# End of a convolution and local-attention kernel: maxima in one row, one block row of P on VectorE, transpose between placements, unread products ahead of the last values

**Profiler page.** How to read it: one execution, slowest core, us unless ns; L and a number is a source line. 1 busy time by engine, 2 the same in 40 slices (tenths; PEclk the granted TensorE clock), 3 DMA queues, 4 the chain that set the end, 5 groups by cost and what they waited for, 6 DMA issues and landing times.

```text
span 399.8 us, 10521 instructions
## 1 busy us (share of the span) xinstructions
PE 385.9 (97%) x3680; PEld 362.4 (91%) x3680; DVE 339.9 (85%) x922; ACT 320.4 (80%) x713; POOL 174.5 (44%) x154
## 2 busy tenths in 40 slices
PE   6999798999999999999999999999999999999994
PEld 4999697999999999999999999999999999999784
DVE  5999989888878988888888988888898888886875
ACT  6544579889797979979797988979797997978882
POOL 6737263635425263543516363552526354230110
PEclk9999999999999999999999999999999999999996
DMA  7320302004050220405031130504022030301003
GB/s 245 156 68 2 119 2 89 33 0 174 2 167 8 71 102 0 171 0 171 0 123 48 30 140 0 171 0 167 4 61 110 0 105 2 107 0 54 3 28 131
DMA packets 11513, 28.58 MB, mean 71 GB/s; under 512 B 2400, under 2 KB 3296, under 8 KB 11488
## 3 DMA queue, kind: packets, MB, share of 16 engines
q1 hardware_dynamic: 10640, 28.20, 20.6%
q10 hardware_dynamic: 848, 0.05, 0.1%
HBM read 19.86 MB, written 8.39 MB: 71 GB/s over the span
## 4 chain that ended last, share of the span: by engine, by line
PE 78%; DVE 11%; ACT 4%; issue 3%; POOL 1%; ACTq 1%; DVEq 0%; POOLq 0%
PE m_ps L464 43%; PE s_ps L542 9%; PE work L474 9%; PE work L516 6%; PE s_ps L525 5%; DVE t L855 3%; PE s_ps L508 2%; PE s_ps L511 2%; PE s_ps L509 2%; ACT pt L724 1%; DVE ab L847 1%; PE m_ps L542 1%; ACT L684 1%; DVE s_ps L897 1%; POOL hid_lo L1197 1%
## 5 line engine op out<-in xcount | busy, mean ns | idle before, releaser
L464 PE MATMUL m_ps<-thi,whi 128*128 128x248 f32 (+1 forms) x576 | 163.9, 285 | 0.6 <-DVE y L968 0.5
L464 PE MATMUL m_ps<-thi,wlo 128*128 128x248 f32 (+1 forms) x576 | 160.5, 279 | 0.0
L464 PE MATMUL m_ps<-tlo,whi 128*128 128x248 f32 (+1 forms) x576 | 159.2, 276 | 0.0
L464 PEld LDWEIGHTS m_ps<-thi,whi 128*128 128x128 f32 x576 | 108.2, 188 | 3.8 <-DVE y L968 0.7
L464 PEld LDWEIGHTS m_ps<-tlo,whi 128*128 128x128 f32 x576 | 109.0, 189 | 0.6
L464 PEld LDWEIGHTS m_ps<-thi,wlo 128*128 128x128 f32 x576 | 108.2, 188 | 0.0
L1197 POOL TENSOR_TENSOR hid_lo<-hid,hid_hi 128x1024 fp32r<-128x1024 f32 x30 | 72.5, 2415 | 22.3 <-ACT hid_hi L674 21.1
L724 ACT COPY pt<-ptc 32x256 f32<-32x256 f32 (+3 forms) x189 | 74.3, 393 | 5.0 <-DVE ptc L1021 0.4
L1174 POOL TENSOR_TENSOR fc<-xp 128x512 f32<-128x512 f32 x16 | 21.4, 1334 | 111.3 <-DVE tlo L862 109.3
L664 ACT ACTIVATE hid<-y,b1eff 128x1024 f32<-128x1024 f32 x31 | 35.7, 1151 | 37.4 <-DVE y L968 22.9
L738 ACT ACTIVATE p_sb<-p_sb,negmax 128x101 f32<-128x101 f32 x128 | 46.8, 369 | 7.3 <-DVE negmax L1002 7.2
(11 more groups left out here) (139 smaller groups left out, 775.8 us busy)
## 6 DMA issues: line engine op xcount, KB each, us to landing
xp<-x_planes SPq DMA_DIRECT2D x16, 640.0 KB, 5.5
xr<-x_rows SPq DMA_DIRECT2D x16, 512.0 KB, 4.1
out<-o_sb SPq DMA_DIRECT2D x28, 256.0 KB, 4.1
out<-y SPq DMA_DIRECT2D x3, 256.0 KB, 2.2
w1T<-w SPq DMA_DIRECT2D x1, 384.0 KB, 3.1
out<-y SPq DMA_DIRECT2D x2, 128.0 KB, 1.9
w2T<-w SPq DMA_DIRECT2D x1, 128.0 KB, 4.4
wqk_in<-w_qk SPq DMA_DIRECT2D x1, 128.0 KB, 4.4
```

Of the source, the lines that this page charges most:

```text
L464: last = pe.matmul(m_ps[:, b, col + first:col + end], a[:, j, dy, half * P:(half + 1) * P], c[:, par, T_PLACE[j], first + by:end + by], st ...
```

**Old kernel.**

| | us |
|---|---|
| median of 3 runs (lowest to highest) | 400.92 (400.87 to 401.61) |
| the profiled execution's own time | 401.61 |
| its span in the profile, first to last instruction | 399.8 |
| TensorE busy | 385.9 (97%) |
| VectorE busy | 339.9 (85%) |
| ScalarE busy | 320.4 (80%) |
| GpSimd busy | 174.5 (44%) |
| mean granted TensorE clock | 0.992 of full speed |

**Reference program.**

```python
# per image, B=16, 32x32 pixels, C=128 channels, float32
perceived = depthwise_conv3x3(x, w_perc) + b_perc        # 3 filters per channel: 384 maps
hid = gelu(einsum('bphw,dp->bdhw', perceived, w_up1) + b_up1)   # 256 maps
h = x + einsum('bdhw,cd->bchw', hid, w_up2) + b_up2
q, k, v = split(einsum('bhwc,dc->bhwd', h, w_qkv) + b_qkv)
scores = stack([(q * shift(pad(k), dy, dx)).sum(-1) for dy, dx in 3x3]) / sqrt(C)
w = softmax(scores)                                       # 9 keys, zero padded borders
out = h + sum_i w[i] * shift(pad(v), dy_i, dx_i)
```

**Patch.** It touches only the end of the program.

- VectorE takes the maxima of both groups one behind the other; the copies of V's second and third part out of PSUM, which stood in front of each group's maxima, come behind them, with the addition of image 13's second half between them.
- Block row 2 of image 14's P is placed by VectorE (`place(0, 2)`) and no longer by ScalarE; the waits on the two placement semaphores move from 9 and 3 to 6 and 6.
- For image 15, both reciprocals of the row sums stand ahead of the first transpose, and the second transpose stands between VectorE's placements of block rows 2 and 3 of the first group.
- TensorE computes five products of 256 columns ahead of the first half of the last image's values, and three ahead of the second. They go to a score bank that is no longer in use and nothing reads them. They start once the first group's maxima are done.
- The two additions of image 14 become one instruction of 1,024 columns (`add_both_h`).

```diff
@@ -578,15 +578,18 @@
                 score(n, hp, 1)
                 values(n, 1, 1)
                 pe.wait_ge(z_done, n * 4 - 2)
-                pe.wait_ge(pt_done, (n - 2) * PLACED + 9)
-                pe.wait_ge(pt_dve_done, 3)
+                pe.wait_ge(pt_done, (n - 2) * PLACED + 6)
+                pe.wait_ge(pt_dve_done, 6)
                 for g in range(2):
                     values(n + 1, 0, g)
                 pe.wait_ge(v_done, n * 3)
                 pe.wait_ge(z_done, n * 4)
-                for g in range(2):
-                    pe.wait_ge(pt_done, (n - 2) * PLACED + 15 + 6 * g)
-                    pe.wait_ge(pt_dve_done, 9 + 6 * g)
+                pe.wait_ge(rmax_done, n * 8 - 4)
+                for g, fillers in enumerate((5, 3)):
+                    for _ in range(fillers):
+                        pe.matmul(s_ps[:, 0, 0:S], whi[:, M_ORDER[0], 0, 0:P], thi[:, 0, 0, :], start=True, stop=True)
+                    pe.wait_ge(pt_done, (n - 2) * PLACED + 12 + 6 * g)
+                    pe.wait_ge(pt_dve_done, 12 + 6 * g)
                     values(n + 2, 1, g)
 
             def body(n, par, conv, attn, store, more):
@@ -775,7 +778,6 @@
                 take_q(n, 0)
                 place(0, 1)
                 take_q(n, 1)
-                place(0, 2)
                 for i in range(T):
                     exp(n, i)
                 for g in range(2):
@@ -996,7 +998,8 @@
 
 
                 dve.wait_ge(z_done, n * 4 + (2 * g - 2))
-                take_v(n, hp, part)
+                if part is not None:
+                    take_v(n, hp, part)
                 for u in range(4):
                     i = 4 * g + u
                     nc.vector.tensor_tensor_reduce(out=p_sb[:, i, 0:KEYS], in0=s_bank(g)[:, u, 0:KEYS],
@@ -1013,8 +1016,8 @@
 
                 dve.wait_ge(pn_done, n * 2 + (g - 1))
                 if is_last(n):
-                    dve.wait_ge(pt_done, (n - 2) * PLACED + 9)
-                    dve.wait_ge(pt_dve_done, 3)
+                    dve.wait_ge(pt_done, (n - 2) * PLACED + 6)
+                    dve.wait_ge(pt_dve_done, 6)
                 elif from_image(n, 2):
                     dve.wait_ge(pt_done, n * PLACED - PLACED)
                 tiles = slice(4 * g, 4 * g + 4)
@@ -1056,26 +1059,36 @@
                 dve.wait_ge(o_ready, n * 2 - 6)
                 place(0, 3)
                 take_v(n, hp, 0)
-                add_zero_keys(n, 0)
-                row_max(n, hp, 0, 1)
-                add_zero_keys(n, 1)
+                place(0, 2)
+                for g in range(2):
+                    add_zero_keys(n, g)
+                    row_max(n, hp, g, None)
                 sums(n, 0)
-                row_max(n, hp, 1, 2)
+                take_v(n, hp, 1)
+                add_h(n, 1, 1)
+                take_v(n, hp, 2)
+                sums(n, 1)
                 turn_p(n, 0)
                 dve.wait_ge(ptc_done, n * 2 - 1)
                 dve.wait_ge(o_ready, n * 2 - 4)
                 place(1, 2, range(0, 4))
-                sums(n, 1)
+                turn_p(n, 1)
                 place(1, 3, range(0, 4))
-                turn_p(n, 1)
                 dve.wait_ge(ptc_done, n * 2)
                 for row in (2, 3):
                     place(1, row, range(4, 8))
-                add_h(n, 1, 1)
-                add_h(n + 1, 0, 0)
-                add_h(n + 1, 0, 1)
+                add_both_h()
                 add_h(n + 2, 1, 0)
                 add_last_h()
+
+            def add_both_h():
+
+
+                n = B + 1
+                dve.wait_ge(o_ready, n * 2 - 4)
+                nc.vector.tensor_tensor(o_of(n - 3).rearrange("p (g c) -> p g c", g=2), m_ps[:, 1:3, :],
+                                        h_of(n - 3, 0)[:, W:W + PIX].rearrange("p (g c) -> p g c", g=2),
+                                        ALU.add).then_inc(o_done, 2)
 
             def add_last_h():
```

**Predicted.** The prediction took the end to be bound by a chain of waits through small work, with TensorE waiting. 0.5 - 0.2 + 1.57 = 1.9 us, less 0.2 us for stores, leaves 1.7 us: 399.2 us, range 398.6 to 400.4.

**After the run.** Change in run time: -0.14%.

| | before | after |
|---|---|---|
| median, us (lowest to highest) | 400.89 (400.83 to 401.94) | 400.50 (400.41 to 400.60) |
| executions | 19 | 19 |
| ratio after / before, 95% interval | | 0.9986 (0.9979 to 0.9992) |
| span of the profiled execution, us | 399.8 | 398.6 |
| its own time, us | 401.61 | 400.41 |

The time fell by 0.39 us, under 0.2%, where 1.7 us was forecast and the range ended at 400.4. One thing has to be seen ahead of all else: the profiled execution of the kernel before took 401.61 us, 0.72 more than its median. The two profiles differ by 1.2 us, the kernels by 0.39.

What follows compares the result with a forecast made beforehand.

Steps and rivals of the forecast that it cites:

- 1.57 us from the clock: Last image's values, second half: unread products fill TensorE's idle stretches, full clock holds to the end, 3.14 us becomes 1.57.
- The forecast's strongest rival: Program's end: clock falls anyway, products only delay, VectorE's longer queue and joined addition eat 0.5 us; 401.0 us, no own chance.
- 0.5 us from the softmax chain: Last image's softmax: exponentials start about 0.5 us earlier, ScalarE's placements end near 392.4 instead of 392.95 us; 0.5 us gained.
- 0.2 us for three unread products: TensorE, ahead of the second half of the last values: three unread products take back 0.2 us of the gain.
- 0.2 us given back by the stores: Program's end: the stores of the last megabyte lie closer together, put at 0.2 us back.

**Why the prediction was wrong.**

The forecast was 399.2 us and the measured time is 400.50: 0.39 us below before instead of 1.7. In what follows, the first late addition is the first of VectorE's additions that stand behind its placement copies; its store opens the last unbroken run of traffic. An ordinary execution of the kernel before is one at its median time; the one profiled took 400.94 us.

**Main cause: the end of this program is set by the stores, not by the last products.** In the ordinary execution of the kernel before, VectorE ends its first late addition at 393.29 us, store traffic starts at 394.12, and 1.31 MB go out without a hole until 397.7; the span ends 1.4 us later, at 399.1. In the changed kernel the first late addition ends at 393.48, traffic runs from 394.33 to 397.2 with 1.05 MB, and the span ends at 398.6. So its stores start 0.2 us later and send 256 KB less, 0.7 us of traffic: 0.5 us less span, and 0.39 in the medians. Six profiles follow one sum: end of the first late addition + 0.85 us + the bytes at 346 to 366 GB/s + 1.3 to 1.4 us. The sum was read from the first four; for the last two kernels of the table it was used ahead of the run and came within 0.2 us (400.2 forecast and 400.36 measured; 400.75, and 400.80 to 400.93 where the clock held). "Split" stands for two instructions in place of the joined addition of image 14, "early" and "late" for the place of image 13's second half, behind the maxima or behind the placements.

| kernel | first late addition ends | traffic | MB | span |
|---|---|---|---|---|
| before, ordinary execution | 393.29 | 394.12 to 397.7 | 1.31 | 399.1 |
| changed | 393.48 | 394.33 to 397.2 | 1.05 | 398.6 |
| changed, additions split | 393.03 | 393.87 to 396.85 | 1.05 | 398.2 |
| changed, one 256 KB store left out | 393.49 | 394.33 to 396.6 | 0.79 | 398.0 |
| changed, split, image 13's half late | 392.64 | 393.5 to 397.1 | 1.31 | 398.5 |
| before, image 13's half early | 393.89 | 394.75 to 397.7 | 1.05 | 399.0 |

The strongest evidence is the changed kernel with the store of image 14's first half left out, 256 KB: its last additions and products stand where they stood, and it took 399.81 us instead of 400.50. The other way round, without the unread products the last values start 0.3 us earlier, and the time stays (400.51 us). The Trainium skill, "DMA: Bandwidth & Descriptors", section "Bandwidth", names about 358 GB/s as the HBM limit of one core. The traffic here is close to it and at times above (1.31 MB in 3.58 us are 366 GB/s, and a single microsecond carried up to 387), so the sum goes by the measured rates.

**Step that failed first: 1.57 us from the clock.** The forecast took the difference of two equal halves of the last values, 1.57 and 3.14 us, as a gain. But the profile it was read from is of an execution that took 401.61 us where the median was 400.92, and both figures stood in the table of the kernel before. The kernel before profiled again took 400.94 us, its clock stayed at 1.00 through the values, and the second half took 1.68 us. Of 48 executions 5 had a mean clock of 0.991 or 0.992, as the profiled one of 401.61 us had, and took 401.53 to 401.99 us. (Of the 19 executions behind the table of times, 5 took 401.21 us or more; of these only the profiled one's clock is known.) In the median there was nothing to win. Even in such an execution the fall costs 0.6 to 1.1 us and not 1.57; that the rest hides behind the stores is argued from the hole in their traffic, not measured by itself. What varies is when the clock falls, not whether: in all eight profiles it is down to half at the end of the span. In the profile of 401.61 us it fell at 393.0 us, ahead of the last values; in the others it fell at 396.0 us or later (396.0 and 396.9 in two of them, 398.0 to 398.4 in five), when TensorE had nothing left to do and the fall cost nothing. The Trainium skill, "TensorE: Matmul & The Clock Gate", Part 1, says of the clock's rise that its time varies from run to run; here the time of the fall varies.

**The forecast's strongest rival, 401.0 us because the clock falls all the same and the unread products only delay: not met.** The clock didn't fall while TensorE had work: 19 of 19 executions of the changed kernel took 400.41 to 400.60 us, at a mean clock of 0.997 or more. But that the unread products did this is not shown. Without them the kernel took 400.51 us, with a clock of 0.997 or more in 11 of 11. The fall ahead of the last values is rarer in the changed kernel for a reason that the runs only point to: the second half of the values starts earlier. In the kernel before with image 13's second half added early it starts at 393.65 us, and a clock of 0.991 came in 6 of 12 executions; in the kernel before at 393.06, and 0.991 or 0.992 came in 5 of 48; in the changed kernel and its four variants at 392.4 to 392.8, and it came in none of 61. With 11 executions without the products against a rate of 5 in 48, whether the products add protection stays open.

**0.5 us from the softmax chain, less 0.2 us for three unread products: right in size, but it reached the end by another path.** The forecast had the exponentials start earlier because VectorE takes over three copies of ScalarE's, and the last values with them. Block row 2 of image 14 fitted into the idle stretch (1.50 us, of which 0.55 was left), exponentials started 0.49 us earlier, the first transpose came at 387.79 us (forecast 388.1), the second at 389.39 as forecast (389.4). With this order alone (additions split, image 13's half late, products in place) the kernel took 400.36 us against 400.92: 0.56 us gained. ScalarE's placements ended at 392.17 us in the changed kernel (forecast 392.4), and the three unread products delay the last values by 0.3 us (392.71 against 392.41 without them, forecast 0.2), which costs nothing here. What carried the gain to the end is VectorE's first late addition: with this order alone it begins at 391.95 instead of 392.60 us, and with it the stores.

**Two terms were missing.** The forecast's sum gave the joined addition and the earlier addition of image 13 no term of their own; only its rival named the joined one, as part of what eats 0.5 us. The early one takes 256 KB out of the last run of traffic and is worth 0.41 us (400.36 to 399.95 us); in the order of the kernel before, the same move gave only 0.1 us where the clock held, as it delayed the first late addition by 0.60 us (393.29 to 393.89) and here by 0.39 (392.64 to 393.03). The joined one costs 0.55 us: with two instructions in its place the changed kernel took 399.95 us instead of 400.50, because the first half of image 14 waits for the second before either is stored (first addition ends at 393.03 against 393.48). The three steps, -0.56 - 0.41 + 0.55 = -0.42 us, lead from the kernel before to the changed one, so they add up by construction (400.92 to 400.50) and are no further evidence; what they show is how the small net gain is made up.

**0.2 us given back by the stores: the right mechanism, in the wrong place of the sum.** The forecast saw that the last megabyte would lie closer together, and added 0.2 us to a sum of TensorE's times. The last two stores landed 2.5 us after their issue, and 2.0 with 256 KB ahead of them left out. The queue of stores was the bound itself, in the kernel before as well, and in an execution without the early fall of the clock no time saved on TensorE behind 393 us could reach the end.

**What to carry to other kernels.**

Before you cost a program's end by the chain of waits, look at whether the DMA engines are still busy after the last instruction: that chain ends at the last issue, and where 2 us of traffic follow without a hole, the end is set by when the first of those stores starts and by how many bytes are behind it. Then a longer instruction that saves overhead but holds back the first store loses, and an early store wins only by what its addition doesn't delay. Compare the profiled execution's own time with the median first; here the two were 0.7 us apart, and the profile held an event that the median doesn't.

**What the runs showed of the hardware.**

The granted clock fell to half (0.50 to 0.51 in the rows) at the end of all eight profiled executions, but at different times: at 393.0 us in one profile of the kernel before, at 398.4 in the other. How often it came ahead of TensorE's last work (by a mean clock of 0.991 or 0.992) moved strongly with a small shift: in 5 of 48 executions with that work starting at 393.06 us behind an idle stretch of 0.56 us, in 6 of 12 with it starting at 393.65 behind 0.88 us, in none of 61 with it starting at 392.4 to 392.8. The starts are those of one profile for each kernel. Its price in time was 0.6 to 1.1 us in the kernel before, where the stores set the end of the other executions, and 1.4 us with 256 KB stored earlier. From the issue of the first late store to its first traffic it took 0.80 to 0.83 us (393.50 to 394.33 in the changed kernel), and from the last traffic to the end of the span 1.3 to 1.4 us, in all six kernels of the table. The Trainium skill, "DMA: Bandwidth & Descriptors", section "Latency and other measured facts", speaks of a fixed cost of about 2 us of a DMA. Here a store of 256 KB with idle DMA engines landed 2.0 us after its issue in all; with about 0.7 us for its bytes (256 KB less saved 0.69 us), the part that doesn't depend on bytes is 1.3 us, an estimate, and the measurement decides.
